# Attention beside a mixture of experts on one core: choices counted tile by tile, rank weights moved out of the scattered rows, and the experts placed after two of four head groups

**Trace summary.** The page is one execution under the profiler, slowest core; times in us unless marked ns, Lnnn a source line. Parts: engine busy times, 40 slices in busy tenths (PEclk is TensorE's granted clock), DMA queues, the critical chain, the costliest instruction groups (busy, mean ns, idle before and its releaser), DMA issues.

```text
span 520.9 us, 6975 instructions
## 1 busy us (share of the span) xinstructions
PE 380.6 (73%) x2250; PEld 251.8 (48%) x2250; DVE 260.1 (50%) x541; ACT 170.9 (33%) x376; POOL 178.0 (34%) x204
## 2 busy tenths in 40 slices
PE   3993577632029898999998989878888886799600
PEld 1552334311015453554554868767777765564400
DVE  5776898940017656577560332332332331047498
ACT  4444200000015341555555333233233242257200
POOL 4655457777720000000000335535535536300000
PEclk9997555555558687899999998999989998599965
DMA  6268876222210007000004888778878845174150
GB/s 198 81 183 235 191 186 210 108 107 107 107 43 1 1 3 162 1 3 2 1 3 122 284 281 272 230 234 265 250 229 261 242 155 162 33 312 143 40 191 30
DMA packets 38900, 73.84 MB, mean 142 GB/s; under 512 B 7094, under 2 KB 25801, under 8 KB 37840
## 3 DMA queue, kind: packets, MB, share of 16 engines
q1 hardware_dynamic: 30192, 47.28, 32.1%
q0 software_dynamic: 8112, 25.71, 13.4%
q10 hardware_dynamic: 560, 0.41, 0.2%
HBM read 50.41 MB, written 25.05 MB: 145 GB/s over the span
## 4 chain that ended last, share of the span: by engine, by line
PE 53%; DVE 20%; another core or an unknown queue 15%; ACT 4%; issue 3%; SPq 2%; DMA 1%; POOL 1%; DVEq 0%; ACTq 0%
PE ps L1071 11%; PE ps L982 9%; PE ps L958 7%; PE ps L1004 7%; DVE rows L1493 4%; PE ps L1080 4%; DVE mx_low L1372 3%; DVE mx L1372 2%; PE ps L891 2%; ACT work L802 2%; PE ps L985 2%; PE ps L962 2%; PE ps L1087 2%; ACT probs L789 2%
## 5 line engine op out<-in xcount | busy, mean ns | idle before, releaser
L693 POOL DMA_INDIRECT rank_results<-work,dst x81 | 79.8, 985 | 224.8 <-ACT work L824 198.0
L789 ACT ACTIVATE probs<-ps 128x128 f32<-128x128 f32 (+3 forms) x192 | 85.3, 491 | 168.6 <-PE ps L985 73.0
L982 PE MATMUL ps<-qz,kz 128*128 128x128 f32 (+3 forms) x192 | 78.3, 459 | 43.7 <-ACT probs L789 35.2
L958 PE MATMUL ps<-kz,qz 96*128 96x512 f32 (+3 forms) x192 | 84.6, 512 | 20.7 <-DVE mx L1372 11.5
L1372 DVE TENSOR_REDUCE mx<-ps 128x1 f32<-128x512 f32 (+3 forms) x88 | 53.8, 638 | 64.1 <-remote 41.6
L982 PEld LDWEIGHTS ps<-qz,kz 128*128 128x128 f32 x192 | 41.3, 219 | 77.4 <-ACT probs L789 55.6
L688 POOL DMA_INDIRECT expert_rows<-rows,slot_i x64 | 63.5, 992 | 20.0 <-issue 18.4
L1421 DVE SCALAR_TENSOR_TENSOR work<-work,ps 96x320 f32<-96x320 f32 x32 | 15.5, 484 | 104.8 <-issue 64.1
L958 PEld LDWEIGHTS ps<-kz,qz 96*128 96x128 f32 x192 | 48.7, 256 | 30.3 <-DVE mx L1372 10.6
L1372 DVE TENSOR_REDUCE mx_low<-ps 128x1 f32<-128x512 f32 x64 | 41.4, 685 | 17.3 <-PE ps L958 15.7
L1004 PE MATMUL ps<-probs,v_aug 128*20 128x512 f32 (+3 forms) x384 | 43.9, 537 | 0.4 <-ACT probs L789 0.4
(11 more groups left out here) (177 smaller groups left out, 450.2 us busy)
## 6 DMA issues: line engine op xcount, KB each, us to landing
work<-rank_results POOLq DMA_DIRECT2D x8, 1024.0 KB, 5.6
gate_up_first<-w_gu SPq DMA_DIRECT2D x8, 768.0 KB
probs<-w_gu SPq DMA_DIRECT2D x8, 768.0 KB
rows<-expert_rows SPq DMA_DIRECT2D x32, 136.0 KB
probs<-expert_rows SPq DMA_DIRECT2D x32, 136.0 KB
qz<-qk_parts SPq DMA_DIRECT2D x16, 256.0 KB, 5.6
rows<-w_down SPq DMA_DIRECT2D x8, 384.0 KB
probs<-w_down SPq DMA_DIRECT2D x8, 384.0 KB
```

The lines of the kernel that those rows point to most:

```text
L693: pool.indirect_dma_start(yd[:, :], bass.IndirectOffsetOnAxis(ap=at, axis=0), source, None, bounds_check=N * K - 1, oob_is_err=False).then ...
L789: act.activation(probs[:, step % 2, j, lo:hi], ps[:, B_BANKS[n % len(B_BANKS)], lo % HALF:(hi - 1) % HALF + 1], ACT.Exp, scale=DK ** -0.5) ...
L958: last = pe.matmul(bank[:, n * width:(n + 1) * width], head_rows(qz, g, j, i, 96), kz[g % SLOTS][0:96, lo // HALF, j, 0:width], start=True ...
L982: last = pe.matmul(bank[:, a:b], head_rows(kz, g, j, kt, P), qz[g % SLOTS][:, lo // HALF, j, a:b], start=True, stop=True, skip_group_check ...
```

**Old kernel.**

| | us |
|---|---|
| runs of the kernel before: 447.47, 452.12, 449.26; median | 449.26 |
| span of the profiled execution, first to last instruction | 520.9 |
| the same execution's own time beside the span | not given separately |
| TensorE busy in it | 380.6 (73%) |
| VectorE busy | 260.1 (50%) |
| GpSimd busy | 178.0 (34%) |
| ScalarE busy | 170.9 (33%) |

**Computes.**

```python
xn = _layernorm(x)
x + attn(xn) + moe(xn)
# attn: 16 heads of 16, rotary positions, causal softmax over 1024 tokens, output projection
# moe: 64 experts, 8 for each token
scores = softmax(x @ gate_weight.T)
topk_w, topk_idx = top_k(scores, 8); topk_w = topk_w / sum(topk_w)
h = silu(x_e @ w_gate[e]) * (x_e @ w_up[e])       # 256 -> 96, for the tokens of expert e
y[token] = sum over its 8 experts of topk_w * (h @ w_down[e])
```

**Modification.** It has five parts.

1. `chosen` is made tile by tile in the loop over tiles (`choose`: where the replaced logits differ from the logits). GpSimd sums the choices of the tiles before (`add_choices`), and `counts` has 5 matmuls. A matmul with `base_b` adds 16384 (`SLOT_BASE`) to the slots of the chosen, so that the mask multiplication goes.
2. A row carries the 8 slots of its token and the number token x 8; it is the same for all ranks, so that the second copy of the rows and the copies into row ends go. GpSimd scatters 64 times from `rows`, tile by tile.
3. `address` finds the rank of a row as the number of its token's slots that are greater than its own: four operations, each waiting for the one before, where there were two.
4. The weights are made during the experts (`differences` in group 0, `weights` in 2, one rank in each of the groups 3 to 10), and are used in `combine`, as 8 operations that multiply a rank's results by its weight and add. ScalarE no longer scales.
5. `BEFORE_EXPERTS = 2`: the experts come after the second group of heads. The gathers go from GpSimd's queue to SP's, and the eight sums stand behind steps 3 to 7 of the third group and 0 to 2 of the fourth. Both buffers for the experts' rows lie beside `probs`, so that the second group's rows are loaded without waiting for the attention.

```diff
-BEFORE_EXPERTS = 3
+BEFORE_EXPERTS = 2
...
+            def choose(t):
+                dve.wait_ge(s_rep, t + 1)
+                dve.tensor_tensor(chosen[:, t, :], slot_map[:, t, :], logits[:, t, :], ALU.not_equal).then_inc(s_chosen, 1)
...
                 rotate(t)
                 if t + LN_BATCHES[1] + 1 < NT:
                     normalise(t + LN_BATCHES[1] + 1)
+                if t >= 2:
+                    choose(t - 2)
                 if t >= 1:
+                    top(t - 1)
                     lo_out(t - 1)
-                    top(t - 1)
-                if t >= 2:
-                    replace(t - 2)
+                    replace(t - 1)
...
-            dve.tensor_scalar(chosen[:, :, :], slot_map[:, :, :], TAKEN, None, ALU.is_equal).then_inc(s_chosen, 1)
...
+            def add_choices(t):
+                pool.wait_ge(s_chosen, t)
+                pool.wait_ge(s_before, t)
+                pool.tensor_tensor(chosen_before[:, t, :], chosen_before[:, t - 1, :], chosen[:, t - 1, :],
+                                   ALU.add).then_inc(s_before, 1)
...
-                link(dve.tensor_tensor(slot_map[:, :, :], slot_map[:, :, :], chosen[:, :, :], ALU.mult))
                 for t in range(NT):
                     dve.max(slot_f[:, t, :], slot_map[:, t, :]).then_inc(s_slotf, 1)
+                    dve.max(rows[:, t, SLOT_AT:SLOT_AT + K], slot_map[:, t, :]).then_inc(s_row, 1)
+                    dve.wait_ge(s_slotf, t + 1)
+                    dve.tensor_scalar(slot_i[:, t, :], slot_f[:, t, :], -1.0 - SLOT_BASE, None, ALU.add).then_inc(s_sloti, 1)
...
-            weights()
-            weights_of_rank(0)
...
-            for k in range(K):
-                pool.wait_ge(s_w, k + 1)
-                link(pool.tensor_copy(copy[:, :, ID:WEIGHT + 1], meta[:, :, k, :]))
-                for t in range(NT):
+            for t in range(NT):
+                pool.wait_ge(s_row, t + 1)
+                pool.wait_ge(s_sloti, t + 1)
+                for k in range(K):
                     pool.indirect_dma_start(xd[:, :], bass.IndirectOffsetOnAxis(ap=slot_i[:, t, k:k + 1], axis=0),
-                                            copy[:, t, :], None).then_inc(s_scat[a], 16)
+                                            rows[:, t, :], None).then_inc(s_scat, 16)
...
-                dve.tensor_tensor(dst[:, n % 4, :], xe[n % 2][:, :, ID], drop[:, n, :], ALU.add).then_inc(s_dst, 1)
-                dve.tensor_copy(w_slot[:, n % 4, :], xe[n % 2][:, :, WEIGHT]).then_inc(s_dst, 1)
+                link(dve.tensor_tensor(later[:, :, :], xe[n % 2][:, :, SLOT_AT:SLOT_AT + K], own, ALU.is_gt))
+                link(dve.tensor_reduce(rank[:, :], later[:, :, :], AX.X, ALU.add))
+                link(dve.tensor_tensor(rank[:, :], rank[:, :], xe[n % 2][:, :, ID], ALU.add))
+                dve.tensor_tensor(dst[:, n % 4, :], rank[:, :], drop[:, n, :], ALU.add).then_inc(s_dst, 1)
...
                         address(n + 1)
                         xT_spare(n + 1)
                         xT_pair(n + 1)
+                    if n == 0:
+                        differences()
+                    if n == 2:
+                        weights()
+                    if 3 <= n < 3 + K:
+                        weights_of_rank(n - 3, 0)
+                        weights_of_rank(n - 3, 1)
...
-                dve.tensor_reduce(y_sum, gathered[t % GBUFS].rearrange("p k d -> p d k"), AX.X, ALU.add).then_inc(s_sum, 1)
-                dve.tensor_tensor(x_sb[:, t, :], x_sb[:, t, :], y_sum, ALU.add).then_inc(s_comb, 1)
+                for k in range(K):
+                    last = dve.scalar_tensor_tensor(x_sb[:, t, :], gathered[t % GBUFS][:, k, :], w_rank[:, t, k:k + 1],
+                                                    x_sb[:, t, :], ALU.mult, ALU.add)
+                    link(last)
...
-            combine_at = {(3, 4): 0, (3, 6): 1}
+            combine_at = {(2 + (3 + t) // NT, (3 + t) % NT): t for t in range(NT)}
-                    if g < 0 and step >= 1:
-                        weights_of_rank(step)
...
+            for t in range(NT):
+                if t >= GBUFS:
+                    if t % 2 == 0 and negs_before + t // 2 - 2 < len(neg_order):
+                        place_negmax(*neg_order[negs_before + t // 2 - 2])
+                    sp.wait_ge(s_sum, t - GBUFS + 1)
+                sp.dma_start(gathered[t % GBUFS], ...
```

More of the change, by code:

```diff
@@ L154, in build @@
         x_sb = sb("x_sb", [P, NT, D])
-        rows_sb = [sb(f"rows{a}", [P, NT * XR]) for a in range(2)]
-        rows, rows_twin = (r[:, :].rearrange("p (t d) -> p t d", d=XR) for r in rows_sb)
+        rows_sb = sb("rows", [P, 2 * (EG + 1) * XR + EG * D])
+        rows = rows_sb[:, 0:NT * XR].rearrange("p (t d) -> p t d", d=XR)
         w_out_sb = sb("w_out_sb", [P, DC, D])
@@ L244, in build @@
         g_first = sb("gate_up_first", [P, EG * W_ROW])
[L245 to L250, removed]
+        xe_size = (EG + 1) * XR
+        wgu = [g_first[:, :], probs_flat[:, 0:EG * W_ROW]]
+        wdn = [rows_sb[:, 2 * xe_size:2 * xe_size + EG * D], probs_flat[:, EG * W_ROW:EG * W_ROW + EG * D]]
+        xe = [rows_sb[:, b * xe_size:(b + 1) * xe_size].rearrange("p (e d) -> p e d", d=XR) for b in range(2)]
         slot0 = [sb("qz0", [P, 2, HG, HALF], F32R), sb("kz0", [P, 2, HG, HALF], F32R)]
@@ L267, in hidden_part @@
             return work[0:I, h_at + n * h_size:h_at + (n + 1) * h_size].rearrange("p (e n) -> p e n", e=2)
+        same = work[:, h_at + 8 * h_size:h_at + 8 * h_size + NT * E].rearrange("p (t e) -> p t e", e=E)
         th, sg, hh = ([hidden_part(2 * a + p) for p in range(2)] for a in range(3))
@@ L333, in build @@
         s_sloti = sem("slot_numbers")
-        s_twin = sem("rows_copied")
         s_pad = sem("row_ends_set")
         s_w = sem("rank_weights")
-        s_scat = [sem(f"rows_scattered{a}") for a in range(2)]
+        s_row = sem("row_slots_set")
+        s_scat = sem("rows_scattered")
         s_first = sem("first_rows_found")
@@ L506, in load_rows @@
                                  xd[bass.ds(at[e] + P, EXTRA), :]).then_inc(s_xx[b], 16)
+            place_negmax(*neg_order[0])
+            load_gate_up(0)
+            stage(2, 1)
+            stage(2, 0)
             def stage_last():
@@ L523, in _ @@
                 stage_last()
-            for a in range(2):
-                sp.wait_ge(s_scat[a], 16 * NT * K // 2)
+            sp.wait_ge(s_scat, 16 * NT * K)
             sp.wait_ge(s_first, 1)
@@ L823, in result @@
                     i = 2 * p + e
[L824 to L825 removed]
+                    last = act.activation(y_sb[b][:, i * D:(i + 1) * D], bank[:, e * D:(e + 1) * D], ACT.Copy)
                 last.then_inc(s_ye, 1)
@@ L1301, in _, with weights_of_rank @@
-            weights()
-            weights_of_rank(0)
+            def weights_of_rank(k, part):
+                if part == 0:
+                    link(dve.tensor_tensor(same, slot_map[:, :, :], slot_f[:, :, k:k + 1].to_broadcast([P, NT, E]),
+                                           ALU.is_equal))
+                    link(dve.tensor_tensor(same, same, logits[:, :, :], ALU.mult))
+                else:
+                    link(dve.tensor_reduce(w_now[:, :], same, AX.X, ALU.add))
+                    link(dve.scalar_tensor_tensor(w_rank[:, :, k], w_now[:, :], 0.5, top_r[:, :], ALU.mult, ALU.mult))
@@ L1352, in tables @@
                     link(dve.tensor_scalar(table_gi[0:1, :, 1], table_e[0:1, :], EG - 1, None, ALU.bitwise_and))
+                    for e in range(EG):
+                        r = slice(e * EXTRA, (e + 1) * EXTRA)
+                        link(dve.scalar_tensor_tensor(drop_spill[r, :, 1], bank[r, n + e:2 * n:EG], lane[r, 3:4],
+                                                      unit_at[r, e::EG], ALU.add, ALU.add))
                     dve.tensor_tensor(table_gi[0:1, :, 2], bank[0:1, n:2 * n], unit_at[0:1, :], ALU.add).then_inc(s_table, 1)
```

196 lines of the change are left out of this document (93 added, 103 removed).

**Effect.** The edit saved 5.0% of the run time.

The changed kernel takes 428.01 us (median of 4, 426.11 to 437.38), the kernel before beside it 448.37 (median of 4): ratio 0.9499, 95% interval 0.941 to 0.9587. The forecast was 415 us, 402 to 441: faster, and inside the range, but 20 us were gained where 34 were forecast.

What follows compares the result with a forecast made beforehand. Bounds by stage: VectorE before the first scores, TensorE in attention and, with short waits, the experts, VectorE at the end. Front -22, experts +2, end -24, sums +10 make -34: from 449.3 to 415 us, range 402 to 441.

Steps and rivals of the forecast that it cites:

- The end: Behind the last projection: six tiles' reductions and additions go, 24 us saved, range 22 to 25.
- The sums: Third and fourth head groups: 64 chained VectorE operations, 30 us in all, cost TensorE 10 us, ends 0 and 22.
- the front: Up to the first scores: earlier counts and ranks moved away save 22 us, range 14 to 28.
- the experts: Expert stage: longer `address` delays TensorE's spare products, 2 us added, bounds 0 and 8; ranks fit VectorE's idle time.
- VectorE starts its first sum at about 12: Third group to fourth group's first output projection: VectorE's copy of `att` at 52 to 53 us, TensorE losing 9 to 10.
- the rival of free sums: Third and fourth groups: all 30 us of sums fit VectorE's idle time; 405 us, chance 0.12.
- The end that I kept for this case: Upper bound for the sums beside the last two groups: 22 us if TensorE also falls to half clock while waiting.
- which leaves just enough room: First maximum to first scores: with 14 us of ranks gone, TensorE is next, 32.41 of 43.76 us busy.
- `choose` held by GpSimd: Loop over tiles: `choose` waits for GpSimd's addition of rotated halves, costing 4 us; 419 us, chance 0.17.
- that rival: Expert stage: the ranks land on the experts' path and cost 21 us; 442 us, chance 0.06.
- The front gains nothing: Front: dense scatters hinder the engines, so earlier starts only wait longer, 22 us lost; 437 us, chance 0.13.
- The slower rival: Two groups behind the experts: both run at TensorE's reduced clock, 2 x 23 us more; 461 us, chance 0.05.

Runs made afterwards that it cites:

- second trace: The kernel before the change, unedited, profiled once more: 451.4 us measured, span 449.7 us.
- the counts undone: Changed kernel with `chosen` found in one operation behind the loop and counted by the long row of small products, as before: 427.60 us, ratio 0.9445.
- first trace: The original profiled execution of the kernel before the change, used for the prediction: span 520.9 us, median of its runs 449.26 us.

**Why the prediction was right, and where its sum was not.**

**The end** (-24, measured -24.2): right, by its own step.

**The sums** (+10, measured +21.8) are the term that was mis-sized. Of the 10.4 us by which the span's gain fell short they are 11.8, the front 4.9; the first group and the experts gave 6.1 back, by luck: over the traces the one varies from 54.2 to 67.0 us and the other from 143.2 to 144.8. The step that failed is "VectorE starts its first sum at about 12 and has 8.5 + 30.4 + 1.4 = 40 in front of that copy: 52 to 53", with TensorE there "about 43 us after the experts". Counted from the first exponentials, VectorE began at 15.0 (337.21 - 322.19), and the copy came 49.6 us later, 41.2 of them busy:

```profile
322.20:337.20 15.00, 15.00 (x91) 9.19 (x91) 9.48 (x17) 6.76 (x18) 0.00 (x0) 0.80 0.72 281
337.20:386.80 49.60, 34.02 (x216) 17.48 (x215) 41.16 (x88) 20.41 (x47) 0.00 (x0) 0.86 0.24 86
```

The work in front was sized fairly in sum (41.2 where I had 40), though a tile took 4.37 with its gap where I took 3.8, above my bound of 4.1. What was wrong is that I let VectorE work through without a gap while TensorE came along undisturbed. They waited for each other in turn: TensorE behind a block of sums, then VectorE for the products that had started late, and TensorE's clock fell with the longer waits (the last section has the numbers). At the copy itself TensorE waited 7.7 us where I expected some 5. TensorE reached the first projection 65.0 us after the first exponentials; with the sums behind everything it reaches it after 47.7 (366.39 - 318.66). A loss of 17.3 where 9 to 10 was forecast. The 21.8 us divide, by the runs: 1.7 for the groups with no sum beside them (35.7 + 72.4 against 106.4 in the kernel before, which had two of its old sums there), 3.3 for the sums one at a time, 7.6 for blocks in the third group, 9.1 for the three in the short steps of the fourth. With that the rival of free sums (405) is out too.

The end that I kept for this case (22, "TensorE also falls to half clock while it waits") is near what came; it stood in the range and not in the sum. That it agrees to 0.2 us is luck: the clock is 5.9 of the 20 us that the blocks cost, idle time 14.1. I had the two numbers for seeing it: the fourth group's first three steps hold 17 of its 72 shares of TensorE's work (9, 3 and 5, by scores and products), 8 of 35.5 us, and were given 13 us of sums.

**The front** (-22, measured -17.1). The mechanism was right, VectorE's ranks ahead of and between the maxima; the term that was too large is the 14 us between them. From the first maximum to the first exponentials the kernel before takes 44.95 us and the changed one 36.86: 8.1 gained. These are the windows of that stretch in the kernel before (second trace), with the ranks back in the front, in the changed kernel and with the counts undone:

```profile
55.30:100.25 44.95, 32.89 (x96) 19.53 (x97) 41.46 (x75) 0.00 (x0) 31.06 (x34) 0.50 0.69 189
```
```profile
50.89:95.83 44.94, 32.88 (x96) 19.49 (x97) 41.47 (x75) 3.75 (x4) 34.26 (x36) 0.50 0.78 234
```
```profile
46.30:83.16 36.86, 32.27 (x96) 19.56 (x97) 31.23 (x56) 7.31 (x4) 27.83 (x30) 0.50 0.93 275
```
```profile
50.69:84.46 33.77, 31.75 (x96) 19.36 (x97) 30.75 (x56) 4.68 (x3) 25.64 (x27) 0.50 0.95 280
```

Two things were wrong. I counted six ranks in this stretch; five stand there, the sixth begins behind the first exponentials (103.31 against 102.75 in the first trace, 100.84 against 100.25 in the second), so it could give 5 x 2.3 = 11.5. And "which leaves just enough room" was wrong by the row beside it: TensorE's 32.41 us don't fit into 43.76 - 14 = 29.8. With the ranks away TensorE, at half clock, is the bound: with the counts undone it is busy 31.75 of 33.77 us, and the stretch is 11.2 shorter than before, nearly the whole 11.5. The changed kernel loses 3.1 of that again, 2.5 of them in the wait for staged data that its lead runs into. So the two savings do not add: the shorter way to the counts gains 0.3 to 1.3 us here (counts undone), while with the ranks still in the front the first exponentials come 4.4 us before those of the kernel before (95.8 against 100.3). The ranks put back cost 12.7 us, 4.6 ahead of the first maximum and 8.1 behind it, where 4 and 14 were forecast.

The first maximum moved from 55.30 to 46.30, 9.0 us where 9 was forecast, and that is partly luck. Against the second trace the counts came 5.4 us earlier (VectorE copies them at 41.79, there at 47.17), not 7, because the 4.89 us of `chosen` were 1.40 there; and the further MAX8 with their waits cost 1.2 us (2.84 against 1.67), not 3. The first scores came at 83, not 79.

**`choose` held by GpSimd.** The rival's mechanism occurred, its price did not. Two of the eight operations start 0.15 us after GpSimd's addition and end 0.07 to 0.09 us behind it; a third, which starts 0.17 us after, runs in 0.21 us, and there GpSimd's own addition takes longer:

```profile
25.14 1.51 POOL L682 TENSOR_TENSOR qk_rot<-rope_c,rope_s 128x512 f32<-128x512 f32 x1 [1.48 <-DVE rope_s L1214]
25.31 0.21 DVE L1238 TENSOR_TENSOR chosen<-routing 128x64 bf16<-128x64 f32 x1
...
28.34 1.37 POOL L682 TENSOR_TENSOR qk_rot<-rope_c,rope_s 128x512 f32<-128x512 f32 x1 [0.96 <-DVE rope_s L1214]
28.49 1.29 DVE L1238 TENSOR_TENSOR chosen<-routing 128x64 bf16<-128x64 f32 x1
```

By the rule of the Trainium skill, "SBUF — State Buffer", Who interferes with whom (a VectorE instruction with two SBUF inputs contends with a GpSimd instruction that reads SBUF), this is what should be seen, and the trace agrees with 1.29 us for 0.21. Why the third did not wait is open. No run shows the 2.2 us by themselves; behind them lies the same wait that swallowed the 4.4 of the counts. The old operation on all 512 columns met GpSimd's memsets: 4.89 us, 3.63 in the counts undone, 1.40 in the second trace of before. Each time it ends 0.28 to 0.29 us behind the end of a memset (46.68, 43.11, 44.20), in the last case with another memset to come. So 3.5 of the 4.89 us at least were an accident of that execution.

**The experts** (+2, measured -1.2). `address` takes 0.73 us in four operations, and moving it away changes nothing (143.7); the wait of TensorE that I took for its price is there in the kernel before too. The -1.2 is within the 143.2 to 144.8 us of this stage over the traces, so I read it as nothing. The ranks fit behind `xT_pair`: that rival is out.

**The front gains nothing** is out as well: the 64 scatters run from 45.01 at 1.26 us each with attention going on beside them,

```profile
45.01 1.19 POOL L697 DMA_INDIRECT expert_rows<-rows,slot_i  x1 [1.01 <-DVE slot_i L1282]
...
125.20 0.96 POOL L697 DMA_INDIRECT expert_rows<-rows,slot_i  x1 [0.30 <-issue]
```

**The slower rival** (two groups at the cold pace, 461) had the right mechanism in part: the clock was 0.86 in the 92.4 us against 0.94 to 0.96 where VectorE does not hold TensorE up. But most of it follows the waits; of the place itself are only the first 9 us behind the experts, at 0.50 to 0.54 with all sums out of the way.

**What the profiled excess was.** I held that 45.9 us of standstill and 23 us of a slow first group made the 71.6 us. The first half is right and the second wrong: that group takes 62.5 us in the second trace and 59.6 in the changed kernel, and the experts had been 24.6 us slow in that execution. The sum did not suffer from it, since both readings of the front gave one number.

Open: what the standstill was, as it did not come back, and so also whether the scatters had to do with it; what the weight loads of L1087 wait for, in the kernel before as well; and what the move of the gathers to SyncE's queue and of the rows beside `probs` are worth by themselves, which no run shows.

**What to carry to other kernels.**

Work for an engine that has time on average still has to be put in pieces no longer than the slack of whoever waits for that engine next: 64 operations cost 20 us in blocks of eight and 3 us one by one, spread by the other engine's work in each step. Compare the two engines' loads step by step, not group by group. And where two savings lie on one path, ask what is next behind the first: the second may be worth nothing, and a stretch gets no shorter than the busy time of the engine that is next.

**What the runs showed of the hardware.**

A wait of TensorE is paid for twice here: after the 7.7 us at 379 the granted clock was 0.50 for the next 4.8 us, and from the wait of 2.98 us before 350.6 over that of 2.41 us before 359.3 to 364 it was 0.67, 0.50 and 0.67 in three stretches, with 1.00 before and after. Behind the experts' last products, with all sums out of the way, it stood at 0.50 for the first 4.3 us and 0.54 for the next 5; TensorE had been busy 1.40 of the 3.70 us ahead, at 0.50 already:

```profile
318.70:323.00 4.30, 4.30 (x19) 3.10 (x18) 3.06 (x6) 1.07 (x4) 0.00 (x0) 0.50 0.61 196
323.00:328.00 5.00, 5.00 (x28) 3.16 (x26) 1.62 (x4) 1.53 (x4) 0.00 (x0) 0.54 1.00 419
```

One profiled execution can be off by 71 us in two places at once, standstill and pace of the experts, with nothing in the code for it; a second trace of the same kernel settled what the first had left to argument.
